# The last sample's attention output on VectorE and in idle score banks, in a four-layer conditioned kernel

## The chip, the cores and the metric

One core of a Trainium2 chip runs the whole program. The metric is the device time of one execution in microseconds (us), from the runtime, and the time before is the median of three executions. The profile is of a further execution, and its times run from the first instruction of the program. PE is TensorE, DVE is VectorE, ACT is ScalarE, POOL is GpSimd, and SP is the engine that issues the DMAs.

## The reference

Eight samples of 512 tokens by 256 channels pass through four layers, each conditioned on a vector per sample. Cut to what matters here, the fourth layer is:

```python
def _rmsnorm(x):
    return x * rsqrt(mean(x * x, axis=-1) + 1e-6)

def _ada_rmsnorm(x, t, gamma_w, beta_w):          # gamma, beta: per sample, per channel
    return (t @ gamma_w.T) * _rmsnorm(x) + (t @ beta_w.T)

x = x + a_alpha * (_attention(_ada_rmsnorm(x, t, ...)) @ W_o.T)      # 16 heads of 16 channels
h = _ada_rmsnorm(x, t, ...)
x = x + f_alpha * ((silu(h @ gate_w.T) * (h @ hidden_w.T)) @ out_w.T + out_b)   # 1024 hidden
```

The first three layers are a low-rank adapter, a gated MLP with quantised weights, and a layer norm.

## The kernel before

Everything is computed in float32. A product of two float32 tiles is made of three matmuls (`matmul3`, lines 81 to 83): high part by high part, low by high, high by low, where a low part is the value less its rounded high part.

The fourth layer runs as a pipeline over the samples. `body(b, ...)` has 32 steps, and each step of sample b's attention carries a piece of work of its neighbours. Each engine has its own `body`, and the order of its instructions is the order in which this code is written out; semaphores tie the engines together. `b - 1` is the sample whose attention has just ended: its output projection, second norm, gate, hidden and first half of the output matrix are computed in body b ("leave"). The second half of the output matrix of sample `b - 2` follows in body b as well ("leave_before"). After the eighth sample (`LAST` = 7) one more body runs, `body(NB, False, False, True, True)` with NB = 8. It has no attention beside it. This body and the four quarters behind it are the end of the program.

What the last body did before, by name:

- `mlp_out(6, 1, quarter)` for quarter 0 to 3, in steps 0 to 3 (`OUT_1`): the second half of the seventh sample's output product, 12 matmuls a quarter, into bank M[1]. `scale(6, 1, 1)` on DVE multiplies the bank by alpha into the buffer `scaled`, and POOL's `add_scaled` adds that to the residual `xres` (semaphore `x5_ready`), which SP then stores.
- `divide_heads` on DVE (lines 1717 and 1722) finishes the last heads at step 2. `out_transposes` (line 1236) turns them at step 4 (`OUT_T`), ACT's `split_o` (1570) makes the high parts, and DVE's `rest_o` (1729) the low ones.
- `project_o(7, i)` for i = 0, 1 in steps 5 and 6 (`WO`): the output projection, 12 matmuls for each half of the tokens, into bank M[i]. DVE's `scale(7, i, 0)` (1745) multiplies by alpha into `scaled`, and POOL's `add_scaled` (1890) adds to `xres` (semaphore `x4_ready`).
- `mean_squares_c` on ACT (1516), `rms_of_c` on POOL (1860, then the power at 1864), `normalise_c` on DVE (1665, two instructions a half, semaphore `c_xn`), `exit_transposes` on PE (1342), `modulate_c` on ACT (1531), and `round_c` on DVE (1680 the high part, and for the last sample 1683 the low part, semaphores `c_hi` and `c_lo`).
- POOL's `add_bias` (1897) adds the output bias over all four tiles of the sample, once both halves are normalised (`c_xn`).
- From step 13 on `mlp_in` and `mlp_out` of sample 7, which fill PE to the end.

`scaled` is half of the tile `xn_c`; the other half is also the buffer of the gate. So a write of `scaled`, or of the second half of `xn_c`, has to wait until POOL has read it. `S` and `ST` are the two pairs of PSUM banks of the attention scores; in the last body no scores are computed. The profile names `M` as fill_pair, `S` and `ST` as score_pair, and `T` and the others as bank.

Of the kernel before, what the change touches and what calls it, by code (L numbers as in the profile page):

```python
# [15 lines left out]
ALU = mybir.AluOpType  # L16
# [989 lines left out]
def transformer(k, stages):  # L1006
# [70 lines left out]

    OUT_1 = (0, 1, 2, 3)
    ENTRY_T, QK, V = (2, 3), (7, 8, 9, 10), (11, 12)
    OUT_T, WO, EXIT_T = 4, (5, 6), (11, 12)  # L1080
    ENTRY_FILL, OUT_FILL = (M[0], T), (T, M[0])
# [35 lines left out]
    with nc.Block() as block:  # L1117
# [108 lines left out]
        def _(pe):  # L1226
# [103 lines left out]
            def project_o(b, i):  # L1330
                pe.wait_ge(o_hi, b * 2 + 2)
                pe.wait_ge(o_lo, b * 2 + 2)
                claim(i, wo_scaled, b * 2 + i + 1)
                token_major(M[i], act_t, 2 * i, 1536, wo_mm)

# [28 lines left out]
            def mlp_out(b, half, quarter):  # L1364
# [13 lines left out]
                if quarter == 3:  # L1378
                    last.then_inc(out_mm, 1)

            def body(b, entry, attend, leave, leave_before):


                for step in range(STEPS):
# [38 lines left out]
                    if leave:  # L1423
                        if step == OUT_T:
                            out_transposes(b - 1, 0)
                            out_transposes(b - 1, 1)
                        if step in EXIT_T:
                            exit_transposes(b - 1, EXIT_T.index(step))
                    if leave_before and step in OUT_1:
                        mlp_out(b - 2, 1, OUT_1.index(step))  # L1430
                    if leave:
                        if step in WO:
                            project_o(b - 1, WO.index(step))
                        for name, half, n in unit(step):
                            if name == "out":
                                mlp_out(b - 1, half, n)
                            else:
                                mlp_in(b - 1, half, n, int(name == "hidden"))
# [61 lines left out]
        def _(act):  # L1500
# [84 lines left out]
            def body(b, entry, attend, leave, leave_before):  # L1585
                for step in range(STEPS):
# [21 lines left out]
                    if leave:  # L1608
                        if step == OUT_T:
                            split_o(b - 1, 0)  # L1610
                            split_o(b - 1, 1)
                        if step - 2 in WO:
                            mean_squares_c(b - 1, WO.index(step - 2))
                        if step in EXIT_T:
                            modulate_c(b - 1, EXIT_T.index(step))
                        for name, half, n in unit(step):
                            if name == "gate":
                                tanh(b - 1, half, n)
                        for name, half, n in unit(step - 1):
                            if name == "hidden":  # L1620
                                split_hidden(b - 1, half, n)
# [30 lines left out]
        def _(dve):  # L1652
# [7 lines left out]
            def normalise_c(b, half):  # L1660
                dve.wait_ge(c_rms, b * 2 + half + 1)
                wait(dve, hid_ready, b * 8)
                wait(dve, x5_ready, b * 2)
                for t in (2 * half, 2 * half + 1):
                    dve.tensor_scalar_mul(xn_c[:, t, :], k.xres[:, b, t * D:(t + 1) * D],
                                          rms_c[:, 2, t:t + 1]).then_inc(c_xn, 1)
# [66 lines left out]
            def scale(b, i, which):  # L1733

                if which == 0:
                    dve.wait_ge(alpha_in, (b + 1) * DMA)
                    dve.wait_ge(wo_mm, b * 2 + i + 1)
                    bank_i = M[i]

                    wait(dve, *((x4_ready, b * 2 + 1) if i else (x5_ready, b * 2)))  # L1740
                else:
                    dve.wait_ge(out_mm, b * 2 + i + 1)
                    bank_i = M[i]
                    wait(dve, *((x5_ready, b * 2 + 1) if i else (x4_ready, b * 2 + 2)))
                dve.tensor_tensor(scaled, bank_i[:, :].rearrange("p (t d) -> p t d", t=2),  # L1745
                                  alpha[:, b % 2, which, :].unsqueeze(1).to_broadcast([P, 2, D]),
                                  ALU.mult).then_inc((wo_scaled, out_scaled)[which], 1)

            def silu(b, half, i):
# [17 lines left out]
            def body(b, entry, attend, leave, leave_before):  # L1767
                for step in range(STEPS):
# [18 lines left out]
                    if leave_before:  # L1787
                        if step == 0:
                            times_hidden(b - 2, 1, 3)
                        if step == OUT_1[3] + 1:  # L1790
                            scale(b - 2, 1, 1)
# [7 lines left out]
                    if leave:  # L1799
                        if step == OUT_T:  # L1800
                            rest_o(b - 1, 0)
                            rest_o(b - 1, 1)
                        if step - 1 in WO:
                            scale(b - 1, WO.index(step - 1), 0)
                        if step in (9, 10):
# [41 lines left out]
        def _(pool):  # L1847
# [64 lines left out]
            def body(b, entry, leave, leave_before):  # L1912
                if leave_before:
                    add_scaled(b - 2, 1, out_scaled, x5_ready)
# [14 lines left out]
                if leave:  # L1929
                    for i in range(2):  # L1930
                        add_scaled(b - 1, i, wo_scaled, x4_ready)
                    for half in range(2):
                        rms_of_c(b - 1, half)
                    if b < NB:
                        for half in range(2):
# [93 lines left out]
```

## Time and profile before

| | before |
|---|---|
| median of 3 executions | 1136.5 us (1136.42 to 1136.93) |
| the profiled execution, its own time | 1136.61 us |
| its span, first to last instruction | 1134.8 us |
| PE busy | 1065.3 us, 94% |
| DVE, ACT, POOL busy | 714.8, 625.4, 377.7 us |
| mean granted TensorE clock | 0.992 of full speed |

The time is 1.8 us longer than the span: it takes in what lies around the program's instructions. The last body begins at about 1069.7 us of the span, where the last attention matmuls are issued.

### The profile page before, as it was taken

The numbers are of one execution on the slowest core, as the hardware profiler recorded it, in microseconds if no ns is written. First come the engines' busy times: TensorE is split into PE (matmuls) and PEld (weight loads), VectorE is DVE, ScalarE is ACT, GpSimd is POOL, SyncE is SP. The second block draws the span as 40 slices with busy tenths as digits, with TensorE's granted clock in tenths as the row PEclk, the third lists the DMA queues.
The fourth block names the chain that finished last, engine by engine and source line by source line (L and its number), as shares of the span: only waits on it lengthen the run. The fifth ranks groups of instructions, "written<-read, shape, count | busy, mean of one in ns | idle before, by whom it ended". The sixth has DMA issues, their size and how long they took to land.

```text
span 1134.8 us, 18673 instructions
## 1 busy us (share of the span) xinstructions
PE 1065.3 (94%) x6962; PEld 726.0 (64%) x6962; DVE 714.8 (63%) x1069; ACT 625.4 (55%) x979; POOL 377.7 (33%) x314
## 2 busy tenths in 40 slices
PE   5679999999998889999999999999999999989968
PEld 2137887787865435666676666666666666647768
DVE  1257877676477787666666666765676665674242
ACT  0126767767666566555646555655564565564431
POOL 0014467455440742313222412331421242132243
PEclk9999999999999999999999999999999999999989
DMA  9992111101311522211311221121131122100000
GB/s 328 406 272 76 38 38 38 38 19 38 94 51 44 174 80 76 78 39 47 125 44 38 91 76 51 66 75 39 47 129 41 47 89 71 48 11 2 20 10 19
DMA packets 50137, 88.36 MB, mean 78 GB/s; under 512 B 9144, under 2 KB 21432, under 8 KB 47808
## 3 DMA queue, kind: packets, MB, share of 16 engines
q1 hardware_dynamic: 45568, 82.97, 21.7%
q10 hardware_dynamic: 4480, 4.20, 1.5%
q8 instruction: 56, 0.92, 0.3%
q14 instruction: 33, 0.27, 0.1%
HBM read 63.79 MB, written 23.09 MB: 77 GB/s over the span
## 4 chain that ended last, share of the span: by engine, by line
PE 66%; DVE 3%; ACT 3%; issue 3%; POOL 1%; POOLq 0%; ACTq 0%; DVEq 0%
PE fill_pair L81 13%; PE bank L1312 11%; PE fill_pair L82 10%; PE fill_pair L83 10%; PE score_pair L1300 8%; PE score_pair L1281 5%; PE bank L1320 2%; ACT probs L1559 1%; PE score_pair L81 1%; PE score_pair L83 1%; PE score_pair L82 1%; DVE act_t_lo L1729 1%; PE bank L1342 1%; DVE maxes L1703 1%; PE bank L1236 1%
## 5 line engine op out<-in xcount | busy, mean ns | idle before, releaser
L1703 DVE TENSOR_REDUCE maxes<-score_pair 128x2 f32<-128x1024 f32 x238 | 291.6, 1226 | 193.4 <-PE score_pair L1281 192.5
L1559 ACT ACTIVATE probs<-score_pair 128x1024 f32<-128x1024 f32 x250 | 255.3, 1022 | 201.6 <-PE score_pair L1300 201.5
L1868 POOL TENSOR_TENSOR hid_lo<-full_c,hid_hi 128x512 fp32r<-128x512 f32 x64 | 83.2, 1300 | 267.2 <-ACT hid_hi L1582 267.2
L81 PE MATMUL fill_pair<-act_t_hi,wt_hi 128*128 128x256 f32 x512 | 156.9, 306 | 1.4 <-DVE act_t_hi L1680 1.4
L82 PE MATMUL fill_pair<-act_t_lo,wt_hi 128*128 128x256 f32 x512 | 145.3, 284 | 0.0
L83 PE MATMUL fill_pair<-act_t_hi,wt_lo 128*128 128x256 f32 x512 | 145.1, 283 | 0.0
L1312 PE MATMUL bank<-probs,v 128*32 128x512 f32 x1024 | 137.3, 608 | 0.3 <-ACT probs L1559 0.2
L81 PEld LDWEIGHTS fill_pair<-act_t_hi,wt_hi 128*128 128x128 f32 x512 | 98.2, 192 | 59.8 <-issue 57.1
L1300 PE MATMUL score_pair<-stack_q,stack_k 49*128 49x512 f32 x500 | 124.4, 494 | 6.4 <-ACT probs L1559 6.3
L81 PE MATMUL score_pair<-up_hi,h_hi 128*128 128x512 f32 x256 | 104.7, 409 | 1.3 <-POOL h_lo L893 1.3
L83 PE MATMUL score_pair<-up_hi,h_lo 128*128 128x512 f32 x256 | 100.3, 392 | 0.0
L82 PE MATMUL score_pair<-up_lo,h_hi 128*128 128x512 f32 x256 | 99.9, 390 | 0.0
L1281 PE MATMUL score_pair<-stack_k,stack_q 48*128 48x512 f32 x476 | 97.1, 404 | 2.7 <-DVE maxes L1703 1.3
L82 PEld LDWEIGHTS fill_pair<-act_t_lo,wt_hi 128*128 128x128 f32 x512 | 98.4, 192 | 0.0
L83 PEld LDWEIGHTS fill_pair<-act_t_hi,wt_lo 128*128 128x128 f32 x512 | 98.2, 192 | 0.0
L81 PE MATMUL fill_pair<-wt_hi,hid_hi 128*128 128x256 f32 x320 | 96.2, 301 | 0.0
L82 PE MATMUL fill_pair<-wt_lo,hid_hi 128*128 128x256 f32 x320 | 90.3, 282 | 0.0
L83 PE MATMUL fill_pair<-wt_hi,hid_lo 128*128 128x256 f32 x320 | 90.1, 282 | 0.0
L1890 POOL TENSOR_TENSOR xres<-xn_c,xres 128x512 f32<-128x512 f32 x32 | 40.9, 1280 | 144.3 <-DVE xn_c L1745 144.1
L1576 ACT ACTIVATE xn_c<-fill_pair 128x512 f32<-128x512 f32 x64 | 38.2, 596 | 85.5 <-PE fill_pair L83 69.7
L1300 PEld LDWEIGHTS score_pair<-stack_q,stack_k 49*128 49x128 f32 x500 | 46.9, 183 | 56.1 <-issue 18.4
L729 DVE SCALAR_TENSOR_TENSOR act_out<-score_pair,rms,gelu 128x512 f32<-128x512 f32 x64 | 47.9, 748 | 52.2 <-ACT gelu L557 39.2
(186 smaller groups left out, 2019.3 us busy)
## 6 DMA issues: line engine op xcount, KB each, us to landing
qk_scratch<-split SPq DMA_DIRECT2D x32, 512.0 KB, 2.8
stack_q<-qk_scratch SPq DMA_DIRECT2D x192, 64.0 KB, 2.2
stack_k<-qk_scratch SPq DMA_DIRECT2D x192, 64.0 KB, 2.2
stage<-wdd_t SPq DMA_DIRECT2D x8, 1024.0 KB, 9.4
stage<-wdu_t SPq DMA_DIRECT2D x8, 1024.0 KB, 11.7
xt<-x_t SPq DMA_DIRECT2D x8, 512.0 KB, 3.8
xres<-x SPq DMA_DIRECT2D x8, 512.0 KB, 5.3
wt_raw<-pieces SPq DMA_DIRECT2D x8, 512.0 KB, 4.2
```

Of the source, the lines that this page charges most:

```text
L81: pe.matmul(out, left[0], right[0], start=start, stop=False)
L82: pe.matmul(out, left[0], right[1], start=False, stop=False)
L83: return pe.matmul(out, left[1], right[0], start=False, stop=stop)
L729: dve.scalar_tensor_tensor(act_out[:, t % 2, g * 512:(g + 1) * 512], bank[2 * g][:, :], rms[:, b % 2, t:t + 1], gelu[:, g, :], ALU.mult, A ...
L1281: last = pe.matmul(pair[:, a, :], stack_q[g][r:r + 3 * DH, jj, t * P:(t + 1) * P], stack_k[g][r:r + 3 * DH, jj, :], start=True, stop=True)
L1300: last = pe.matmul(pair[:, a, :], stack_k[g][r:r + 3 * DH + 1, jj, t * P:(t + 1) * P], stack_q[g][r:r + 3 * DH + 1, jj, :], start=True, st ...
L1312: last = pe.matmul(PV[32 * j:32 * j + 32, :], v[:, t, VW * h:VW * h + 32], probs[:, t % 2, j, :], start=t == 0, stop=t == TT - 1)
L1559: act.activation(probs[:, t % 2, 2 * jj:2 * jj + 2, :], pair[:, :, :], ACT.Exp, scale=DH ** -0.5).then_inc(exp_ready, 1)
L1576: act.activation(gate, M[half][:, :], ACT.Tanh, scale=0.5).then_inc(tanh_ready, 1)
L1703: dve.tensor_reduce(out[:, :, 4 * jj + t], pair[:, :, :], axis=AX.X, op=ALU.max).then_inc(max_ready, 1)
L1868: pool.tensor_tensor(out, value, hi, ALU.subtract)\
L1890: pool.tensor_tensor(part, scaled.rearrange("p t d -> p (t d)"), part, ALU.add)\
```

## The change

It touches the last body (b = NB) only. For that body `OUT_T` moves from step 4 to 2 and `WO` from (5, 6) to (3, 4). Quarter 3 of the seventh sample's output product moves from step 3 to 5, behind the two projections, and 16 matmuls whose result nobody reads (`keep_busy`, into ST) follow it. The projection of the last sample goes to the score banks S. On DVE each `scale` of the projection is followed by the sum into `xres`, which POOL made before. POOL makes the seventh sample's sum between the statistics of the two halves, not at the body's start.

```diff
-    OUT_1 = (0, 1, 2, 3)
+    OUT_1 = lambda b: (0, 1, 2, 5) if b == NB else (0, 1, 2, 3)
+    WO_BANK = lambda b, i: S[:, i, :] if b == LAST else M[i]
-    OUT_T, WO, EXIT_T = 4, (5, 6), (11, 12)
+    OUT_T, WO = lambda b: 2 if b == NB else 4, lambda b: (3, 4) if b == NB else (5, 6)
+    EXIT_T = (11, 12)
...
             def project_o(b, i):
                 pe.wait_ge(o_hi, b * 2 + 2)
                 pe.wait_ge(o_lo, b * 2 + 2)
-                claim(i, wo_scaled, b * 2 + i + 1)
-                token_major(M[i], act_t, 2 * i, 1536, wo_mm)
+                if b < LAST:
+                    claim(i, wo_scaled, b * 2 + i + 1)
+                token_major(WO_BANK(b, i), act_t, 2 * i, 1536, wo_mm)
...
+            def keep_busy(count):
+                for _ in range(count):
+                    pe.matmul(ST[:, 0, 0:D], W[0][:, G_QKVO, 0:P], W[0][:, G_QKVO, 0:D],
+                              start=True, stop=True)
...
+                    if b == NB and step == OUT_1(b)[3]:
+                        keep_busy(16)
...
             def normalise_c(b, half):
                 dve.wait_ge(c_rms, b * 2 + half + 1)
                 wait(dve, hid_ready, b * 8)
-                wait(dve, x5_ready, b * 2)
+                if b < LAST or half:
+                    wait(dve, x5_ready, b * 2)
...
                 if which == 0:
-                    bank_i = M[i]
-                    wait(dve, *((x4_ready, b * 2 + 1) if i else (x5_ready, b * 2)))
+                    bank_i = WO_BANK(b, i)
+                    wait(dve, *((x4_ready, b * 2 + 1) if i else (x5_ready, b * 2 - (b == LAST))))
                 else:
...
+                    if (b, i) == (LAST - 1, 1):
+                        dve.wait_ge(x4_ready, NB * 2)
...
+                if b == LAST and which == 0:
+                    dve.wait_ge(wo_scaled, b * 2 + i + 1)
+                    part = k.xres[:, b, i * 512:(i + 1) * 512]
+                    dve.tensor_tensor(part, scaled.rearrange("p t d -> p (t d)"), part, ALU.add)\
+                       .then_inc(x4_ready, 1)
...
             def body(b, entry, leave, leave_before):
-                if leave_before:
+                if leave_before and b < NB:
                     add_scaled(b - 2, 1, out_scaled, x5_ready)
...
                 if leave:
-                    for i in range(2):
-                        add_scaled(b - 1, i, wo_scaled, x4_ready)
+                    if b < NB:
+                        for i in range(2):
+                            add_scaled(b - 1, i, wo_scaled, x4_ready)
                     for half in range(2):
                         rms_of_c(b - 1, half)
+                        if b == NB and half == 0:
+                            add_scaled(b - 2, 1, out_scaled, x5_ready)
```

DVE in the last body, from the division of the last heads to the second norm of the last sample, before (the semaphores that a row waits for stand in brackets):

```order
977 L1722 TENSOR_TENSOR heads<-bank,inverse 128x4x64 [waits inv_ready]
978 L1745 TENSOR_TENSOR xn_c<-fill_pair,alpha 128x512 [waits x5_ready,out_mm]
979 L1729 TENSOR_TENSOR act_t_lo<-bank,act_t_hi 128x512 [waits o_hi]
980 L1729 TENSOR_TENSOR act_t_lo<-fill_pair,act_t_hi 128x512 [waits o_hi]
981 L1745 TENSOR_TENSOR xn_c<-fill_pair,alpha 128x512 [waits x5_ready,wo_mm,alpha_in]
982 L1745 TENSOR_TENSOR xn_c<-fill_pair,alpha 128x512 [waits x4_ready,wo_mm,alpha_in]
983 L1665 TENSOR_SCALAR xn_c<-xres,rms_c 128x256 [waits x5_ready,hid_ready,c_rms]
```

The same place on DVE in the changed kernel, whose line numbers are some 15 higher (L1760 is `scale`, L1766 the new sum, L1679 the norm):

```order
977 L1736 TENSOR_TENSOR heads<-bank,inverse 128x4x64 [waits inv_ready]
978 L1743 TENSOR_TENSOR act_t_lo<-bank,act_t_hi 128x512 [waits o_hi]
979 L1743 TENSOR_TENSOR act_t_lo<-fill_pair,act_t_hi 128x512 [waits o_hi]
980 L1760 TENSOR_TENSOR xn_c<-score_pair,alpha 128x512 [waits x5_ready,wo_mm,alpha_in]
981 L1766 TENSOR_TENSOR xres<-xn_c,xres 128x512 [waits wo_scaled]
982 L1760 TENSOR_TENSOR xn_c<-score_pair,alpha 128x512 [waits x4_ready,wo_mm,alpha_in]
983 L1766 TENSOR_TENSOR xres<-xn_c,xres 128x512 [waits wo_scaled]
984 L1760 TENSOR_TENSOR xn_c<-fill_pair,alpha 128x512 [waits x4_ready,x5_ready,out_mm]
985 L1679 TENSOR_SCALAR xn_c<-xres,rms_c 128x256 [waits hid_ready,c_rms]
```

The seventh sample's scale has moved from ahead of the low parts to behind both sums of the last sample, and the two sums are new on this engine.

POOL from the seventh sample's sum to the bias of the last sample, before:

```order
246 L1890 TENSOR_TENSOR xres<-xn_c,xres 128x512 [waits out_sc]
247 L1884 TENSOR_TENSOR alpha_bias<-alpha,out_bias 128x256 [waits x4b_ready,alpha_in,t_params]
248 L1890 TENSOR_TENSOR xres<-xn_c,xres 128x512 [waits wo_scaled] x2
249 L1860 TENSOR_SCALAR rms_c<-rms_c 128x2 [waits c_ms]
250 L1864 TENSOR_TENSOR rms_c<-rms_c,mhalf 128x2 [waits c_xn,c_mse]
251 L1860 TENSOR_SCALAR rms_c<-rms_c 128x2 [waits c_ms]
252 L1864 TENSOR_TENSOR rms_c<-rms_c,mhalf 128x2 [waits c_xn,c_mse]
253 L1897 TENSOR_TENSOR xres<-xres,alpha_bias 128x1024 [waits c_xn,ab_ready]
```

The same place on POOL in the changed kernel (L1910 is `add_scaled`, L1880 and L1884 the statistics, L1917 the bias):

```order
246 L1904 TENSOR_TENSOR alpha_bias<-alpha,out_bias 128x256 [waits x4b_ready,alpha_in,t_params]
247 L1880 TENSOR_SCALAR rms_c<-rms_c 128x2 [waits c_ms]
248 L1884 TENSOR_TENSOR rms_c<-rms_c,mhalf 128x2 [waits c_xn,c_mse]
249 L1910 TENSOR_TENSOR xres<-xn_c,xres 128x512 [waits out_sc]
250 L1880 TENSOR_SCALAR rms_c<-rms_c 128x2 [waits c_ms]
251 L1884 TENSOR_TENSOR rms_c<-rms_c,mhalf 128x2 [waits c_xn,c_mse]
252 L1917 TENSOR_TENSOR xres<-xres,alpha_bias 128x1024 [waits c_xn,ab_ready]
```

Two of POOL's sums are gone, and the third stands between the first half's statistics and the second's.

## Rows read from the trace of the kernel before

**Rows 1.** The profile's page: busy time of PE, and the granted clock in 40 slices.
```profile
PE 1065.3 (94%) x6962; PEld 726.0 (64%) x6962; DVE 714.8 (63%) x1069; ACT 625.4 (55%) x979; POOL 377.7 (33%) x314
...
PEclk9999999999999999999999999999999999999989
```

**Rows 2.** The chain of waits in the last body: start us, us, what.
```profile
1082.19 1.28 POOL xres L1890
...
1089.60 1.74 DVE act_t_hi L1680
```

**Rows 3.** Timeline of PE: start us, us, what, and idle time before it with its releaser.
```profile
1074.09 0.28 PE L81 MATMUL fill_pair<-wt_hi,hid_hi 128*128 128x256 f32 x1
...
1075.53 0.28 PE L81 MATMUL fill_pair<-wt_hi,hid_hi 128*128 128x256 f32 x1
...
1076.96 0.60 PE L1236 MATMUL bank<-ident,heads 128*128 128x128 f32 x4
1077.40 0.60 PE L1236 MATMUL fill_pair<-ident,heads 128*128 128x128 f32 x4
1079.67 0.35 PE L81 MATMUL fill_pair<-wt_hi,act_t_hi 128*128 128x256 f32 x1 [1.67 <-DVE act_t_lo L1729]
...
1087.39 1.11 PE L1342 MATMUL bank<-ident,xn_c 128*128 128x128 f32 x4 [4.63 <-DVE xn_c L1665]
...
1092.15 0.55 PE L81 MATMUL fill_pair<-act_t_hi,wt_hi 128*128 128x256 f32 x1 [1.36 <-DVE act_t_hi L1680]
```

**Rows 4.** Timeline of DVE in the last body.
```profile
1073.14 0.42 DVE L1722 TENSOR_TENSOR heads<-bank,inverse 128x256 f32<-128x256 f32 x1
1077.16 0.69 DVE L1745 TENSOR_TENSOR xn_c<-fill_pair,alpha 128x512 f32<-128x512 f32 x1 [3.60 <-PE fill_pair L83]
...
1081.42 0.69 DVE L1745 TENSOR_TENSOR xn_c<-fill_pair,alpha 128x512 f32<-128x512 f32 x1 [1.90 <-PE fill_pair L83]
1083.60 0.69 DVE L1745 TENSOR_TENSOR xn_c<-fill_pair,alpha 128x512 f32<-128x512 f32 x1 [1.48 <-POOL xres L1890]
1086.72 0.61 DVE L1665 TENSOR_SCALAR xn_c<-xres,rms_c 128x256 f32<-128x256 f32 x2 [2.44 <-POOL rms_c L1864]
1087.94 0.62 DVE L1665 TENSOR_SCALAR xn_c<-xres,rms_c 128x256 f32<-128x256 f32 x2 [0.60 <-POOL rms_c L1864]
1089.60 1.73 DVE L1680 CAST act_t_hi<-full_c 128x512 fp32r<-128x512 f32 x1 [1.04 <-ACT full_c L1531]
1091.36 0.69 DVE L1683 TENSOR_TENSOR act_t_lo<-full_c,act_t_hi 128x512 fp32r<-128x512 f32 x1
```

**Rows 5.** Timeline of ACT in the last body: the mean squares of the first half.
```profile
1083.55 0.42 ACT L1516 ACTIVATE junk<-xres 128x256 bf16<-128x256 f32 x1 [4.86 <-POOL xres L1890]
...
1084.41 0.19 ACT L1516 ACTIVATION_READ_ACCUMULATOR junk<-xres 128x1 f32 x1
```

**Rows 6.** Timeline of POOL in the last body.
```profile
1082.19 1.27 POOL L1890 TENSOR_TENSOR xres<-xn_c,xres 128x512 f32<-128x512 f32 x1 [2.31 <-DVE xn_c L1745]
1084.37 1.26 POOL L1890 TENSOR_TENSOR xres<-xn_c,xres 128x512 f32<-128x512 f32 x1 [0.90 <-DVE xn_c L1745]
...
1085.98 0.71 POOL L1864 TENSOR_TENSOR rms_c<-rms_c,mhalf 128x2 f32<-128x2 f32 x1
1086.84 0.28 POOL L1860 TENSOR_SCALAR rms_c<-rms_c 128x2 f32<-128x2 f32 x1 [0.15 <-ACT junk L1516]
...
1088.70 2.35 POOL L1897 TENSOR_TENSOR xres<-xres,alpha_bias 128x1024 f32<-128x1024 f32 x1 [0.79 <-DVE xn_c L1665]
```

**Rows 7.** Two DVE lines (min/median/max ns, first and last start), and POOL's timeline beside their longest.
```profile
L860 DVE TENSOR_TENSOR b<-b,row x3: 2274/2283/4419, 126.9 to 144.4; 128x2048 f32<-128x2048 f32 x3
...
126.78 2.38 POOL L911 TENSOR_TENSOR xres<-xres,bu 128x1024 f32<-128x1024 f32 x1
...
L764 DVE TENSOR_SCALAR xres<-xres,mv,rstd x32: 399/406/1537, 147.2 to 411.1; 128x256 f32<-128x256 f32 x32
...
370.58 2.37 POOL L1868 TENSOR_TENSOR hid_lo<-split,hid_hi 128x1024 fp32r<-128x1024 f32 x1 [27.11 <-DVE hid_hi L1674]
```

**Rows 8.** Stretches of the last body: us, then PE, PEld, DVE, ACT, POOL busy, PEclk, DMA, GB/s.
```profile
1085.50:1092.15 6.65, 2.20 (x8) 1.45 (x9) 3.75 (x7) 3.05 (x8) 4.35 (x6) 0.50 0.00 1
1092.15:1095.75 3.60, 3.60 (x17) 3.60 (x18) 0.96 (x3) 0.60 (x1) 0.00 (x0) 0.50 0.00 0
```

More of the change, by code:

```diff
@@ L1423, in body @@
                     if leave:
-                        if step == OUT_T:
+                        if step == OUT_T(b):
                             out_transposes(b - 1, 0)
@@ L1428, in body @@
                             exit_transposes(b - 1, EXIT_T.index(step))
-                    if leave_before and step in OUT_1:
-                        mlp_out(b - 2, 1, OUT_1.index(step))
+                    if leave_before and step in OUT_1(b):
+                        mlp_out(b - 2, 1, OUT_1(b).index(step))
+                    if b == NB and step == OUT_1(b)[3]:
+                        keep_busy(16)
                     if leave:
-                        if step in WO:
-                            project_o(b - 1, WO.index(step))
+                        if step in WO(b):
+                            project_o(b - 1, WO(b).index(step))
                         for name, half, n in unit(step):
@@ L1608, in body @@
                     if leave:
-                        if step == OUT_T:
+                        if step == OUT_T(b):
                             split_o(b - 1, 0)
                             split_o(b - 1, 1)
-                        if step - 2 in WO:
-                            mean_squares_c(b - 1, WO.index(step - 2))
+                        if step - 2 in WO(b):
+                            mean_squares_c(b - 1, WO(b).index(step - 2))
                         if step in EXIT_T:
@@ L1789, in body @@
                             times_hidden(b - 2, 1, 3)
-                        if step == OUT_1[3] + 1:
+                        if step == OUT_1(b)[3] + 1:
                             scale(b - 2, 1, 1)
@@ L1799, in body @@
                     if leave:
-                        if step == OUT_T:
+                        if step == OUT_T(b):
                             rest_o(b - 1, 0)
                             rest_o(b - 1, 1)
-                        if step - 1 in WO:
-                            scale(b - 1, WO.index(step - 1), 0)
+                        if step - 1 in WO(b):
+                            scale(b - 1, WO(b).index(step - 1), 0)
                         if step in (9, 10):
```

## The prediction

> **What bounds the kernel now.** I began with the page. PE is busy 94% of the span and its granted clock is at 9 tenths or more in all slices but one near the end [rows 1], so over most of the program only less PE work would help, and this change adds PE work. What it can win lies where PE stands idle, so the timeline of the last body is read next. There PE waits three times: 1.67 us for the low parts of the heads, 4.63 us for the second norm, and 1.36 us for the rounding behind it [rows 3]. From 1092.15 us on PE runs the last sample's MLP, and that stretch to the end is the same in both kernels. So the whole question is when the matmul of 1092.15 can start, and at which clock. The chain of waits passes through POOL's sum at 1082.19 and through the cast at 1089.60 [rows 2], which says that the path there is in DVE, ACT and POOL and not in PE. Times below are of the profiled execution (span 1134.8, own time 1136.61, which is 0.11 above the median of 1136.5).
>
> **The transposes, two steps earlier.** The last heads are ready at 1073.14 + 0.42 = 1073.56 [rows 4]. Quarter 1 of the seventh sample's output ends where quarter 2 begins, at 1074.09. The transposes can be issued there and not at 1076.96 [rows 3]: 2.87 us earlier. From the first transpose to the first matmul of the projection it took 1079.67 - 1076.96 = 2.71 us [rows 3], through ACT and DVE, which have nothing else to do. So the projection starts at 1076.80. The quarter that stays between is hidden: eight transposes at 0.44 us for four (1076.96 to 1077.40) and twelve matmuls at 1.44 us (1074.09 to 1075.53) end at 1076.41 [rows 3]. PE then waits 0.4 us, not 1.67.
>
> **The projection and its sums.** The first scale ran 1.75 us behind the first matmul of the projection (1079.67 to 1081.42) [rows 3, 4]. New: 1078.55 to 1079.24. Then the sum on DVE. The trace has no such instruction in this place; the nearest is the subtraction at 1091.36, with the same shape and both inputs in SBUF, 0.69 us and 0.03 us behind the one before [rows 4]. Bounds: 0.69, and POOL's 1.27 for the very sum [rows 6]. I take 0.69, as the row is of the same engine. The first half's residual is ready at 1079.97. The second half's projection is done 1.44 us behind the first's, so its scale runs at 1079.99 and its sum ends at 1081.41. Before, POOL's two sums ended at 1083.46 and 1085.63 [rows 6], and the second scale stood 1.48 us waiting for the buffer `scaled` [rows 4]. From the first matmul to the last sum it was 1085.63 - 1079.67 = 5.96 us; now it is 1081.41 - 1076.80 = 4.61. That is 1.35 us on top of 2.87, so 4.22 us.
>
> **What is given back.** Quarter 3 runs behind the projections, from 1076.80 + 2.88 = 1079.68. Its scale ran 1.63 us behind its first matmul (1075.53 to 1077.16) [rows 3, 4], which would be 1081.31, but DVE is free at 1081.41 only; so 1081.44 to 1082.13. POOL's sum of it can start at 1082.21. ACT's squares of the first half began 0.09 us behind the residual and ended 1.05 us later (1083.55 to 1084.41 + 0.19) [rows 5, 6]: new, 1080.05 to 1081.10, and for the second half 1081.49 to 1082.54. POOL's statistics of the first half start at 1081.18 and take 0.28 us beside a busy DVE, a gap of 0.08, and 0.71 [rows 6]: they end at 1082.25. The seventh sample's sum follows at once, 1.27 us, to 1083.50. Only then come the second half's statistics, though their input was there at 1082.54. From the end of such a sum to the second norm it took 1086.72 - 1085.63 = 1.09 us [rows 4, 6], so the norm's last half runs at 1084.60 and ends 0.62 us later, at 1085.22. Before it ended at 1088.56 [rows 4]. Gain: 3.34 us. Put as a sum: 2.87 + 1.35 - 0.88, where 0.88 is the sum that now stands ahead of the second half's statistics (3.19 us from the residual to the norm, before 2.31).
>
> **The lock between DVE and POOL.** The rows show that some DVE instructions do not run beside POOL's. The sum at L860 has both inputs in SBUF and takes 2.28 us, but 4.42 where POOL's addition of 126.78 to 129.16 covers it, as long as if it had waited for that to end; L764, a scaling from SBUF, takes 0.41 us but 1.54 beside POOL's 370.58 to 372.95 [rows 7]. So the new sums on DVE could cost more than 0.69. Here POOL has nothing to run from 1073 to 1081.2, and the price is a few tenths at the most, for POOL's first statistic. The first half's norm is another matter: POOL's sum of the seventh sample gets in ahead of it at 1082.25, and the norm ends at about 1083.9 and not 1082.9. That is not on the path, as the second half's norm ends at 1085.22 anyway.
>
> The Trainium skill has this as a rule ("SBUF — State Buffer", section "Who interferes with whom"): a VectorE instruction with two inputs in SBUF, or a copy, cast or scaling from SBUF to SBUF, contends with a GpSimd instruction that reads SBUF, and who comes first holds the ports for its whole length. By that rule the change trades a POOL sum that blocks DVE for a DVE sum that blocks POOL; the trace agrees, with the two pairs of durations above. Without the rule the sum would be the same within 0.2 us.
>
> **From the norm to the MLP.** From the end of the norm's second half to the first MLP matmul it was 1092.15 - 1088.56 = 3.59 us. It is made of POOL's bias (starts 0.14 us behind the norm, 2.35 us), during which the cast of the first half does not get through: it stands from 1089.60 and takes 1.73 us, and ends 0.28 us behind POOL. Then 0.69 us for the low part [rows 4, 6]. In the changed kernel the bias starts at 1085.36, and the cast is ready between 1085.6 and 1086.1, still behind it. So the same 3.59 us hold, and the MLP starts at 1088.81, 3.34 us earlier. Were the cast first on the ports, the low part would be blocked instead, for about the same time.
>
> **The clock and the 16 matmuls.** The clock went to its lower level (1.2 of 2.4 GHz) at 1085.5, after 2.7 us without a matmul (PE's wait began at 1087.39 - 4.63 = 1082.76) [rows 3], and stayed there to 1095.75, so that 17 matmuls of the MLP took 3.60 us [rows 8]; at 0.12 us each (1.44 for twelve) they would take 2.04. So 1.56 us are lost there. The 16 matmuls cost 16 x 0.12 = 1.9 us, from 1081.1 to 1083.1, while PE would wait for the norm, which lets it go on at 1083.9: nothing. Without that cover they would cost those 1.9 us. Behind them PE has two sets of transposes and waits of about 0.8, 1.1 and 2.4 us. The trace has no such pattern. Bounds: the clock never falls (1.56 us more gain), or it falls late and stays low as long as here, 10.25 us, all of it in the MLP: (10.25 - 3.60) x (1 - 0.12 / 0.212) = 2.9 us less gain. Between these I take the stretch as before, 3.6 us in the MLP, because the busy share up to the MLP is not much better than in the row (two sets of transposes in 5.7 us against two in 6.65). So 0.
>
> **Sum.** 1136.61 - 3.34 = 1133.27, and 0.11 less against the median: 1133.2 us.
>
> **Rivals.** *The clock stays full.* For it: the longest wait of PE shrinks from 4.63 to about 2.4 us. Against it: the row's clock fell after 2.7 us, and busy time is thin. Time: 1133.2 - 1.56 = 1131.6. The Trainium skill says ("TensorE: Matmul & The Clock Gate", section "What's actually happening") that activity lifts the throttle and idleness brings it back; by it either outcome is possible here.
> *The cast gets through.* If the first half's cast and low part both get ahead of POOL's bias, the MLP starts at about 1085.7 + 0.42 + 0.03 + 0.69 + 0.1 = 1086.9, and the time is 1131.3. For it: the norm's first half could end early, at 1082.9. Against: the bias is released 0.14 us behind the second norm, and both instructions must be in before.
> *The gain is lost in the low clock.* The upper bound above: 1133.2 + 2.9 = 1136.1, no change. A partial case lies at 1134.5 to 1135.5.
> *Slower.* The clock falls already while the projections run, as PE waited for the low parts just ahead, and stays low into the MLP. Then the 36 matmuls of projections and quarter 3, on which POOL's sum and so the second norm now hang, cost 36 x 0.092 = 3.3 us more, which eats the gain, and a low MLP adds up to 2.9: 1139.4. It decides from the point where the clock is low for all 36 and for 2.3 us more of loss behind. Against it: at 1079.67 the clock was full in spite of a wait of 1.67 us [rows 3], and now that wait is 0.4.
>
> **How the numbers follow.** Chances: the forecast 0.60 (its own range 1132.5 to 1134.1: the sum that may cost more, half a microsecond of the clock either way), clock full 0.12, cast through 0.07, gain lost or partly lost 0.15, slower 0.06. A run tells 0.2% (2.3 us) from no change, so faster means under 1134.2. Faster: 0.60 + 0.12 + 0.07 less a tail of 0.03, so 0.76. Same 0.18, slower 0.06. The range from 1131.3 to 1135.0 leaves out the slower case, about half of the lost one, and small tails below.
>
> **What would show it.** In the changed profile: first transposes of the heads at 1074.1, the projection at 1076.8, sums of 0.69 us on DVE that end near 1080.0 and 1081.4, POOL's sum between its statistics at 1082.2, the second norm's end at 1085.2, the MLP's first matmul at 1088.8, and some 17 MLP matmuls at the low clock. I am wrong if the wait ahead of the MLP is not ended by the cast and the low part, if the sums take over 1 us, or if the clock's low stretch covers much more or none of the MLP.

## The result, and the profile after

| | before | after |
|---|---|---|
| median | 1136.5 us (1134.75 to 1136.93, 9 runs) | 1133.06 us (1131.66 to 1134.85, 9 runs) |
| ratio, 95% interval | | 0.9972 [0.9964, 0.998] |
| profiled execution, own time and span | 1136.61, 1134.8 us | 1131.66, 1129.8 us |

The changed kernel's median is 3.4 us lower, and the interval of the ratio lies clear of 1. The forecast was 1133.2 us.

The page of the changed kernel, PE's busy time and the granted clock in 40 slices:

```profile
PE 1064.7 (94%) x6978; PEld 726.8 (64%) x6978; DVE 717.6 (64%) x1071; ACT 625.3 (55%) x979; POOL 375.0 (33%) x312
...
PEclk9979999999999999999999999999999999999999
```

PE is as busy as before, although 16 matmuls were added. The slice near the end that showed a lower digit in [rows 1] shows 9 tenths now. The 7 near the start belongs to a low stretch of this one execution, far ahead of the change.

The two profiled spans differ by 5.0 us and the medians by 3.4 us. Where does the rest come from? The last attention matmuls are issued ahead of everything that the change touches, so they can serve as a fixed point. Here they are in PE's timeline of the kernel before, and then what follows them in that of the changed kernel (start, duration, and in brackets the wait ahead and what ended it; `issue` there means that the profile shows no releaser):

```profile
1069.68 0.64 PE L1312 MATMUL bank<-probs,v 128*32 128x512 f32 x4
```

```profile
1068.03 0.64 PE L1316 MATMUL bank<-probs,v 128*32 128x512 f32 x4
...
1072.43 0.60 PE L1240 MATMUL bank<-ident,heads 128*128 128x128 f32 x4
1072.86 0.60 PE L1240 MATMUL fill_pair<-ident,heads 128*128 128x128 f32 x4
...
1075.13 0.35 PE L81 MATMUL score_pair<-wt_hi,act_t_hi 128*128 128x256 f32 x1 [0.24 <-DVE act_t_lo L1743]
...
1078.07 0.28 PE L81 MATMUL fill_pair<-wt_hi,hid_hi 128*128 128x256 f32 x1
...
1079.51 2.08 PE L1389 MATMUL score_pair<-wt_hi 128*128 128x256 f32 x16
1082.50 0.66 PE L1347 MATMUL bank<-ident,xn_c 128*128 128x128 f32 x4 [0.92 <-DVE xn_c L1679]
1084.36 0.63 PE L1347 MATMUL bank<-ident,xn_c 128*128 128x128 f32 x4 [1.20 <-ACT full_c L1544]
1087.34 0.55 PE L81 MATMUL fill_pair<-act_t_hi,wt_hi 128*128 128x256 f32 x1 [2.35 <-DVE act_t_hi L1694]
```

So 1.65 us of the shorter span had been gained ahead of the change (1069.68 to 1068.03). Across the twelve profiles this point lies anywhere from 1068.03 to 1071.97, with the same instructions ahead of it. The distances behind it repeat to 0.03 us wherever the code is the same. From here on every time is therefore also given as a distance from that first attention matmul, and steps are compared by those.

What PE shows: the wait for the low parts fell from 1.67 to 0.24 us, and the wait of 4.63 us ahead of the second norm's transposes [rows 3] has become 16 spare matmuls and a wait of 0.92 us. The wait of 1.20 us between the two sets of transposes is as before. The wait for the rounding has grown from 1.36 to 2.35 us: the low part of the first half is now the last thing that PE lacks. The first matmul of the MLP stands at a distance of 19.31, where it stood at 22.47 (1092.15 - 1069.68). That is 3.16 us.

DVE's timeline of the changed kernel, same columns:

```profile
1076.88 0.69 DVE L1760 TENSOR_TENSOR xn_c<-score_pair,alpha 128x512 f32<-128x512 f32 x1 [1.90 <-issue]
1077.61 0.69 DVE L1766 TENSOR_TENSOR xres<-xn_c,xres 128x512 f32<-128x512 f32 x1
1078.43 0.69 DVE L1760 TENSOR_TENSOR xn_c<-score_pair,alpha 128x512 f32<-128x512 f32 x1
1079.16 0.69 DVE L1766 TENSOR_TENSOR xres<-xn_c,xres 128x512 f32<-128x512 f32 x1
1079.98 0.69 DVE L1760 TENSOR_TENSOR xn_c<-fill_pair,alpha 128x512 f32<-128x512 f32 x1
1080.72 1.72 DVE L1679 TENSOR_SCALAR xn_c<-xres,rms_c 128x256 f32<-128x256 f32 x2
1083.13 0.62 DVE L1679 TENSOR_SCALAR xn_c<-xres,rms_c 128x256 f32<-128x256 f32 x2 [0.68 <-POOL rms_c L1884]
1084.25 2.27 DVE L1694 CAST act_t_hi<-full_c 128x512 fp32r<-128x512 f32 x1 [0.51 <-ACT full_c L1544]
1086.55 0.69 DVE L1697 TENSOR_TENSOR act_t_lo<-full_c,act_t_hi 128x512 fp32r<-128x512 f32 x1
```

And POOL's:

```profile
1079.52 0.38 POOL L1880 TENSOR_SCALAR rms_c<-rms_c 128x2 f32<-128x2 f32 x1 [7.19 <-ACT junk L1529]
1079.98 0.71 POOL L1884 TENSOR_TENSOR rms_c<-rms_c,mhalf 128x2 f32<-128x2 f32 x1
1080.75 1.27 POOL L1910 TENSOR_TENSOR xres<-xn_c,xres 128x512 f32<-128x512 f32 x1
1082.11 0.19 POOL L1880 TENSOR_SCALAR rms_c<-rms_c 128x2 f32<-128x2 f32 x1
1082.38 0.71 POOL L1884 TENSOR_TENSOR rms_c<-rms_c,mhalf 128x2 f32<-128x2 f32 x1
1083.88 2.34 POOL L1917 TENSOR_TENSOR xres<-xres,alpha_bias 128x1024 f32<-128x1024 f32 x1 [0.80 <-DVE xn_c L1679]
```

The reader is to see three pairs. DVE's two sums (L1766) take 0.69 us each. POOL is idle beside the first, and beside the second it has only its statistic of 1079.52, which began after the sum. DVE's norm of the first half starts at 1080.72 and takes 1.72 us instead of 0.62, because POOL's sum runs from 1080.75 to 1082.02. And the cast starts at 1084.25 and ends at 1086.52, 0.30 us behind POOL's bias (1083.88 to 1086.22), as the cast of 1089.60 ended behind the bias of 1088.70 before [rows 4, 6].

The chain of waits of the changed kernel (start, duration, what) names the same two:

```profile
1080.72 1.74 DVE xn_c L1679 x2
...
1084.25 2.28 DVE act_t_hi L1694
```

The second of them sets the time. The first is hidden in the main: on DVE the cast follows the second norm, which ends at 1083.75, and POOL's bias starts at 1083.88. With an earlier first norm the cast could start 0.1 us ahead of the bias at best, and the low part would stand behind it. No run takes away this block alone, so what it costs here is not shown; once the bias is held back it costs 1.10 us (experiment 5). Last, the windows around the start of the MLP (busy time and instructions of PE, PEld, DVE, ACT, POOL, then the granted clock, DMA share, GB/s):

```profile
1083.16:1086.98 3.82, 0.63 (x4) 0.42 (x4) 3.28 (x4) 2.04 (x4) 2.34 (x1) 1.00 0.16 54
1087.34:1090.40 3.06, 3.06 (x14) 3.06 (x15) 0.93 (x2) 0.12 (x1) 0.00 (x0) 0.50 0.00 0
1090.40:1106.00 15.60, 15.60 (x125) 15.01 (x124) 5.51 (x8) 4.45 (x8) 5.15 (x4) 1.00 0.01 1
```

The clock stayed full through both sets of transposes and fell at 1086.98, near the end of the wait of 2.35 us. The MLP ran 3.06 us at the lower level (1.2 GHz), where it had run 3.60 us [rows 8]. From the MLP's first matmul to the end of the span it is 42.51 us, before 42.63.

### The profile page after: what moved, and what is told of

Same layout as the page of the kernel before. It is cut to its first block, busy times and chain, and to the rows that moved or that the text cites. A ratio compares the mean times of both kernels' runs of the same rounds, so it can differ in the third digit from the quotient of the medians.

```text
span 1129.8 us, 18705 instructions
## 1 busy us (share of the span) xinstructions
PE 1064.7 (94%) x6978; PEld 726.8 (64%) x6978; DVE 717.6 (64%) x1071; ACT 625.3 (55%) x979; POOL 375.0 (33%) x312
## 4 chain that ended last, share of the span: by engine, by line
PE 65%; issue 3%; DVE 3%; ACT 3%; POOL 1%; POOLq 0%; ACTq 0%; DVEq 0%
PE fill_pair L81 13%; PE bank L1316 11%; PE fill_pair L82 10%; PE fill_pair L83 10%; PE score_pair L1304 8%; PE score_pair L1285 5%; PE bank L1324 2%; ACT probs L1572 1%; PE score_pair L81 1%; PE score_pair L83 1%; PE score_pair L82 1%; DVE maxes L1717 1%; DVE act_t_lo L1743 1%; PE bank L1347 1%; PE bank L419 1%
## 5 line engine op out<-in xcount | busy, mean ns | idle before, releaser
L1910 POOL TENSOR_TENSOR xres<-xn_c,xres 128x512 f32<-128x512 f32 x30 | 38.4, 1280 | 136.5 <-DVE xn_c L1760 136.2
```

The source lines that it names most:

```text
L1910: pool.tensor_tensor(part, scaled.rearrange("p t d -> p (t d)"), part, ALU.add)\
```

## The experiments

All ten, with the distances from the last attention matmuls to three points, and how long the MLP ran at the lower clock in the profile. The ratio is to the kernel before, run beside each: its median there was 1136.18 us for no_fill, pool_sums, dve_sums and bias_late, 1137.21 for before_bias_late, seventh_late, both and both_warm, and 1136.48 for the last two. Kernels of different groups are better compared by ratio. The distances and the low clock are of one execution each.

| kernel | median us | ratio [95%] | norm of half 2 ends | MLP starts | span ends | low clock on the MLP |
|---|---|---|---|---|---|---|
| before | 1136.5 | | 18.87 | 22.47 | 65.1 | 3.60 |
| after | 1133.06 | 0.9972 [0.9964, 0.998] | 15.71 | 19.31 | 61.8 | 3.06 |
| no_fill | 1132.89 | 0.9972 [0.9963, 0.9982] | 15.70 | 19.31 | 61.8 | 3.37 |
| pool_sums | 1134.78 | 0.999 [0.9981, 0.9998] | 17.15 | 20.75 | 64.1 | 5.35 |
| dve_sums | 1135.93 | 0.9997 [0.9986, 1.0007] | 17.67 | 21.27 | 64.1 | 4.06 |
| bias_late | 1130.3 | 0.9952 [0.994, 0.9965] | 15.73 | 17.49 | 58.8 | 0.00 |
| before_bias_late | 1135.84 | 0.9992 [0.9983, 1.0] | 18.87 | 21.17 | 64.4 | 5.02 |
| seventh_late | 1131.74 | 0.9957 [0.9944, 0.997] | 14.79 | 18.39 | 60.9 | 3.41 |
| both | 1128.8 | 0.993 [0.9916, 0.9943] | 14.80 | 16.39 | 57.6 | 0.00 |
| both_warm | 1128.18 | 0.993 [0.9917, 0.9943] | 14.81 | 16.38 | 57.6 | 0.00 |
| both_no_fill | 1130.19 | 0.995 [0.9935, 0.9965] | 14.79 | 16.37 | 58.9 | 3.00 |
| bias_late_no_fill | 1132.76 | 0.9964 [0.9951, 0.9977] | 15.72 | 17.48 | 60.8 | 5.17 |

My theory was the prediction's: 3.16 us come from an earlier projection and from DVE's sums, less POOL's sum between the statistics, and the 16 matmuls and the clock give nothing. The first rival: the 16 matmuls are what made it faster, through the clock. The second: the lock between DVE and POOL is no lock, so the cast is long for another reason.

**1. Without the 16 matmuls (no_fill).** The changed kernel, less:

```diff
-                    if b == NB and step == OUT_1(b)[3]:
-                        keep_busy(16)
```

> The changed kernel without the 16 matmuls that nobody reads. My theory: they lie in a wait of PE and cost nothing, and they do not hold the clock up as far as the MLP, so the time is that of the changed kernel, 1133.1 us within 0.6, and from the last attention matmuls to the MLP's first matmul it is 19.3 us as there. Rival, the matmuls are what keeps the clock's low stretch short: then the low stretch falls on more of the MLP than the 3.05 us of the changed kernel's profile, up to some 6 us, and the time is 1134.0 to 1134.5.

The median is 1132.89 us beside 1133.06, and the MLP starts at the same distance, 19.31. PE waits 2.82 us in the place of the 16 matmuls. The window of the MLP's low stretch in this kernel:

```profile
1088.13:1091.50 3.37, 3.37 (x16) 3.37 (x17) 0.93 (x2) 0.43 (x1) 0.00 (x0) 0.50 0.00 0
```

So 3.37 us of the MLP are low and not 3.06. The matmuls did act on the clock, but where it costs nothing: without them it fell at 1084.67, in time for the second set of transposes, and the whole low stretch is twice as long.

```profile
1084.67:1091.50 6.83, 4.46 (x20) 4.12 (x21) 3.98 (x4) 1.79 (x4) 2.34 (x1) 0.50 0.00 1
```

The second set of transposes takes 1.09 us here and 0.63 in the changed kernel, and PE then waits 1.89 us for the cast and the low part and not 2.35. The matmuls cost nothing and bring nothing that the times can tell. The first rival falls.

**2. POOL makes the sums again (pool_sums).** The changed kernel with DVE's sum taken out of `scale` and, on POOL:

```diff
-                    if b < NB:
-                        for i in range(2):
-                            add_scaled(b - 1, i, wo_scaled, x4_ready)
+                    for i in range(2):
+                        add_scaled(b - 1, i, wo_scaled, x4_ready)
```

> The changed kernel with POOL again making the two sums of the last sample, everything else as changed. By my sum the second norm then ends 1.5 us later and the distance from the last attention matmuls to the MLP's first matmul grows from 19.3 to 20.8 us; time 1134.6. Rival, the earlier transposes and the spare banks are the whole gain and the engine of the sums is of no account: 19.3 us and 1133.1.

The MLP starts 1.44 us later (20.75 beside 19.31). DVE's scales in this kernel:

```profile
1080.84 0.69 DVE L1760 TENSOR_TENSOR xn_c<-score_pair,alpha 128x512 f32<-128x512 f32 x1 [1.91 <-issue]
1083.03 0.69 DVE L1760 TENSOR_TENSOR xn_c<-score_pair,alpha 128x512 f32<-128x512 f32 x1 [1.50 <-POOL xres L1905]
```

The second scale stands 1.50 us for POOL to read `scaled`, the wait of 1.48 us of [rows 4]. The span ends 2.3 us later, as the low clock takes 5.35 us of the MLP on top. This kernel still has the earlier projection and POOL's sum between the statistics, and starts its MLP 1.72 us ahead of the kernel before (22.47 - 20.75). The earlier projection by itself was not run.

**3. DVE's sums alone (dve_sums).** The kernel before, its order kept, with the new sum in `scale` and POOL's two sums under `if b < NB:`.

> The kernel before with one edit, the two sums of the last sample on DVE; the order on PE and the banks as before. By my sum 1.35 us are gained: from the last attention matmuls to the MLP 22.47 - 1.35 = 21.1 us, time 1135.1. Rival, that the sums on DVE only pay together with the moved steps: 22.4 us, time 1136.5. If DVE's sums are blocked by POOL's sum of the seventh sample, which stands at the start of the body here, they are not seen at 0.7 us.

DVE's sums and POOL's first statistic in this kernel:

```profile
1083.78 0.69 DVE L1751 TENSOR_TENSOR xres<-xn_c,xres 128x512 f32<-128x512 f32 x1
...
1085.33 0.69 DVE L1751 TENSOR_TENSOR xres<-xn_c,xres 128x512 f32<-128x512 f32 x1
```

```profile
1085.69 0.38 POOL L1865 TENSOR_SCALAR rms_c<-rms_c 128x2 f32<-128x2 f32 x1 [4.17 <-ACT junk L1516]
```

The MLP starts 1.20 us earlier (21.27 beside 22.47). The ratio cannot be told from 1: 0.9997 [0.9986, 1.0007]. The clock is low for 4.06 us of the MLP, and the end of the span comes 0.97 us earlier, so a fifth of the 1.20 is lost to the clock. This term is plain in the trace and too small for the times.

**4. The bias behind both low parts (bias_late, before_bias_late).** POOL's bias in the last body waits until DVE has rounded both halves, so it cannot stand beside the cast:

```diff
                 pool.wait_ge(c_xn, b*4 + 4)
+                if b == LAST:
+                    pool.wait_ge(c_lo, b * 2 + 2)
```

> The changed kernel with one wait more: POOL's output bias of the last sample starts only when both halves' low parts are made. If the shared ports of DVE and POOL are what delays the first cast (2.27 us in the changed kernel's profile), it takes 0.42 us, the MLP starts 1.85 us earlier, 17.5 us behind the last attention matmuls, and the time is 1131.2. Rival, the cast's length has another cause, such as ACT writing its input at that time: the cast stays at 2.3 us, and the time at 1133.1.

> The kernel before with the late bias alone. If the shared ports delay the first cast there too (1.73 us from 1089.60), it takes 0.42 us, the low part ends at 1090.75 and the MLP starts at about 1090.85, 1.3 us earlier than the 1092.15 of before: from the last attention matmuls 22.47 - 1.3 = 21.2 us, time 1134.9 if the clock's low stretch is as before. Rival, that the second half's chain is the longer one there: less than 0.5 us.

The first half's cast and low part of bias_late, and where the bias went:

```profile
1085.53 0.43 DVE L1694 CAST act_t_hi<-full_c 128x512 fp32r<-128x512 f32 x1 [0.51 <-ACT full_c L1544]
1085.99 0.69 DVE L1697 TENSOR_TENSOR act_t_lo<-full_c,act_t_hi 128x512 fp32r<-128x512 f32 x1
```

```profile
1088.68 2.40 POOL L1919 TENSOR_TENSOR xres<-xres,alpha_bias 128x1024 f32<-128x1024 f32 x1 [4.31 <-DVE act_t_lo L1697]
```

The same cast takes 0.43 us and not 2.27, and the MLP starts 1.82 us earlier (17.49 beside 19.31). In the kernel before it is 1.30 us. The second rival falls: POOL's instruction is the reason. The Trainium skill says ("SBUF — State Buffer", section "Who interferes with whom") that who issues first has the shared ports for a whole instruction while the other blocks; this pair, 2.27 us beside POOL's bias and 0.43 us without it, agrees.

PE's wait ahead of the MLP is 0.52 us now, and the clock does not fall at all:

```profile
1086.78:1100.00 13.22, 13.22 (x102) 12.52 (x103) 6.64 (x10) 4.51 (x10) 5.96 (x4) 1.00 0.00 1
```

That is worth 1.2 us more (MLP's first matmul to the end 41.3 us beside 42.51): the span ends 3.0 us earlier for a wait that shrank by 1.82. In the kernel before, the late bias alone pays less than its wait: before_bias_late starts its MLP 1.30 us earlier and ends 0.7 us earlier, with 5.02 us of low clock, and the interval of its ratio reaches 1.

**5. POOL's sum of the seventh sample out of the way (seventh_late, both, both_warm).** The seventh sample's last scale on DVE moves between the two roundings, POOL's sum of it behind the bias, and the norm no longer waits for it:

```diff
-                        if step == OUT_1(b)[3] + 1:
+                        if step == OUT_1(b)[3] + 1 and b < NB:
                             scale(b - 2, 1, 1)
+                        if step == EXIT_T[1] and b == NB:
+                            dve.wait_ge(c_xt, NB * 2)
+                            scale(b - 2, 1, 1)
...
-                        if b == NB and half == 0:
-                            add_scaled(b - 2, 1, out_scaled, x5_ready)
...
                     add_bias(b - 1)
+                    if b == NB:
+                        add_scaled(b - 2, 1, out_scaled, x5_ready)
```

The output scale of the last sample's first half also waits until POOL has read the buffer. `both` is this and the late bias; `both_warm` adds 8 and 4 spare matmuls behind the two sets of transposes.

> The changed kernel with the seventh sample's scale on DVE and its sum on POOL moved behind the last sample's norm (DVE between the two roundings, POOL behind the bias). My theory: the sum between POOL's statistics delays the second norm by 1.0 us, so the norm's last half ends 1.04 us earlier, POOL's bias too, and the MLP starts 18.3 us behind the last attention matmuls and not 19.3; time 1132.0. Rival, the second half's statistics hang on something else, such as ACT's squares: no more than 0.2 us.

> Late bias and late seventh sum together. Then only the first half's norm is on the path, and it is no longer blocked by POOL's sum: cast and low part by 2.8 us earlier than in the changed kernel, the MLP starts 16.5 us behind the last attention matmuls. With the clock's low stretch off the MLP, as the late bias alone had it, the time is 1128.9; with it on as in the changed kernel, 1130.2. Rival, the two share one gain: 1130.3, as the late bias alone.

> Both, and 8 and 4 matmuls more that nobody reads behind the two sets of transposes of the norm. They lie in PE's waits and should cost nothing. If the clock falls in some executions of the kernel without them, this one is up to 1.3 us faster and its times spread less; if it stays full there anyway, the same, 1128.9; if they get in the way of the MLP's first matmul, 0.5 us slower.

In seventh_late the norm of the second half and the MLP come 0.92 us earlier (18.39 beside 19.31). The first norm, no longer beside POOL's sum, takes 0.62 us and not 1.72; the gain of 0.92 is the sum's own place in POOL's queue, since the second norm waits for POOL's statistic and not for the first norm. In DVE's timeline the cast is still long:

```profile
1083.16 0.61 DVE L1679 TENSOR_SCALAR xn_c<-xres,rms_c 128x256 f32<-128x256 f32 x2 [0.86 <-POOL rms_c L1889]
1084.10 2.45 DVE L1694 CAST act_t_hi<-full_c 128x512 fp32r<-128x512 f32 x1 [0.33 <-ACT full_c L1544]
```

It started 0.18 us behind POOL's bias (1083.92 to 1086.26) and ended 0.29 us behind its end. `both` starts the MLP at 16.39, 1.10 us ahead of bias_late. That is what the block had added to the first norm (1.72 - 0.62): with the bias out of the way the cast hangs on the first norm, so the block that was hidden in the changed kernel is then the next thing on the path. The span ends at 57.6; the median of 1128.8 us, ratio 0.993 [0.9916, 0.9943], lies 4.3 us under the changed kernel's, and the two intervals do not overlap. The extra matmuls of both_warm, on a clock that is full already in the profile, bring nothing: the same ratio.

**6. The two again without the 16 matmuls (both_no_fill, bias_late_no_fill).** In the changed kernel the 16 matmuls were of no account. Are they, where the waits behind them are short?

> Late bias and late seventh sum, without any matmul that nobody reads. The MLP starts 16.4 us behind the last attention matmuls as with them. PE then waits about 2 us for the norm, then 1.1 and 0.5 us around the transposes. Theory: with the waits so short the 16 matmuls still do nothing most of the time: 1128.8 within 0.5. Rival, they hold the clock full here, as it was full throughout the MLP in both kernels with late bias that had them: low stretch of some 3 us on the MLP in the profile, and 1130.0.

> The late bias without the 16 matmuls. The longest wait of PE, for the norm, is now 3.2 us. Theory: here the clock falls, so the gain of the late bias shrinks from 2.8 to about 1.8 us: low stretch of 2 to 4 us on the MLP in the profile, 1131.3. Rival, the 16 matmuls are of no account in any of these kernels: no low stretch on the MLP, 1130.3.

PE around the transposes in `both`:

```profile
1080.83 2.08 PE L1389 MATMUL score_pair<-wt_hi 128*128 128x256 f32 x16
1082.75 0.63 PE L1347 MATMUL bank<-ident,xn_c 128*128 128x128 f32 x4
1084.58 0.63 PE L1347 MATMUL bank<-ident,xn_c 128*128 128x128 f32 x4 [1.20 <-ACT full_c L1544]
1085.73 0.36 PE L81 MATMUL fill_pair<-act_t_hi,wt_hi 128*128 128x256 f32 x1 [0.52 <-issue]
```

And in both_no_fill:

```profile
1084.60 0.66 PE L1347 MATMUL bank<-ident,xn_c 128*128 128x128 f32 x4 [1.73 <-DVE xn_c L1677]
...
1087.60 0.55 PE L81 MATMUL fill_pair<-act_t_hi,wt_hi 128*128 128x256 f32 x1 [0.52 <-issue]
```

The first MLP matmul takes 0.36 us in the one and 0.55 in the other: here the clock had fallen, and it stayed low for 3.00 us. The spans end at 57.6 and 58.9, 1.3 us apart, though the MLP starts at the same distance. The medians are 1128.8 and 1130.19; their two intervals against the kernel before overlap, so the clock in the traces carries this more than the times do. With the late bias alone the difference in the profiles is larger: 0.00 and 5.17 us of low clock, ends at 58.8 and 60.8, medians 1130.3 and 1132.76. But against the kernel before beside each the ratios are 0.9952 and 0.9964, and these intervals overlap too. So that the fill keeps the clock full rests on one profile of each of four kernels; the times point the same way and do not settle it. For bias_late_no_fill I had expected the clock to fall, and it did, for longer than expected. For both_no_fill I had expected the fill to be of no account, and the profile and the median of 1130.19 speak against that.

## Why the prediction was right

**The earlier projection.** Forecast 2.87 us. The projection starts at a distance of 7.10 where it had started at 9.99: 2.89. PE's wait ahead of it was 0.24 us and not 0.4.

**The sums on DVE.** Forecast 0.69 each and 1.35 us in all. The duration held. From the projection's first matmul to the last sum it was 5.96 us and is 4.72 (1075.13 to 1079.85), so 1.24 and not 1.35. The 0.11 is a gap: the second scale, which writes the buffer that the sum has just read, starts 0.13 us behind that sum's end (1078.30 to 1078.43), and I had let it follow at once. The third scale has the same gap (1079.85 to 1079.98), though PE's last matmul for it began at 1079.39 and took 0.28 us, so the gap does not come from PE. A sum that reads what the scale has just written starts 0.04 us behind it (1077.57 to 1077.61). Done alone the sums were worth 1.20 (dve_sums), undone 1.44 (pool_sums).

**What is given back.** Forecast 0.88 us, from the last residual to the second norm 3.19 us and before 2.31. It was 3.28 (1079.85 to 1083.13), so 0.97. Two things came later than forecast and met at the start of POOL's sum (1080.75): POOL's statistics, which ended at 1080.69, as the first took 0.38 us beside DVE's sum where I had taken 0.28, and the seventh sample's scale, which ended at 1080.67 behind two gaps of 0.13. The prediction had allowed a few tenths for the first and nothing for the gaps. Undone, this term gave 0.92 us (seventh_late).

**The sum of the steps** is 2.89 + 1.24 - 0.97 = 3.16 us, forecast 3.34. The two terms that were mis-sized lie 0.2 us off together. The forecast's first norm was blocked as said (1.72 us for two instructions), and ended at 1082.44, 1.3 us ahead of the second norm. The reason that I gave for its being off the path was not the whole one: the cast of the first half does hang on the first norm, as the chain of waits shows, and what hides the block is POOL's bias, which the second norm lets go. With the bias held back the block cost 1.10 us (bias_late against `both`).

**From the norm to the MLP.** Forecast the same 3.59 us, with the cast behind the bias. It was 1087.34 - 1083.75 = 3.59. The rival in which the cast gets through did not happen by itself; bias_late made it happen, and gave 1130.3 us where the rival said 1131.3. The clock was also full in it, which the rival had not counted.

**The 16 matmuls cost nothing.** Right, by no_fill: the MLP starts at the same distance without them.

**The clock.** Forecast 3.6 us low on the MLP and 17 matmuls; it was 3.06 us and 14 matmuls. By [rows 8] that would be (3.60 - 3.06) x (1 - 0.12 / 0.212) = 0.23 us of gain; the MLP's stretch became 0.12 shorter (42.63 to 42.51). With the 3.16 of the steps the end of the span moved by 3.28, where 3.34 was forecast. That this term came out near nothing was in good part luck. I took the stretch of before because the busy share up to the MLP looked much the same, and that did not hold: the clock stayed full through both sets of transposes and fell only at 1086.98, in the wait behind them, and the whole low stretch was 3.4 us (1086.98 to 1090.40) where it had been 10.25. Most of it happened to lie on the MLP. In the other kernels between nothing and 5.35 us of the MLP was low, which by 0.43 us for each is up to 1.6 us less and 0.8 us more than was forecast. It did not move the time here, but it matters for the next step: in bias_late, where this last wait is short, the clock did not fall.

**The fourth rival, slower,** needed a low clock over the projections. It was full there: PEclk is 1.00 from 1075.13 to 1079.80, while the 36 matmuls of the projections and quarter 3 ran.

Open: what shifts the fixed point by up to 3.9 us between executions. The traces place it in about the first 430 us (the first `move_v` of the program comes at 425.0 to 428.9, and from there to the fixed point it is 643.0 to 643.1 us in every profile). The clock goes with a part of it. In four profiles (pool_sums, dve_sums, both_no_fill, bias_late_no_fill) PEclk is 0.57 to 0.60 from 394 to 402 us, with PE busy throughout, and their fixed point lies at 1071.2 or later; in the other eight it is 0.87 to 1.00, and the point lies at 1069.7 or earlier. Whether the low clock is the cause was not tested.

## What to carry to other kernels

Where a core has one stage with waits at its end, read which instruction ends the last of them and what runs beside it on POOL: here a bias addition that nobody needed for long cost 1.8 us, and holding it back brought the end of the profiled span forward by 3.0 us, nearly as much as the whole change. Then look at what was hidden behind it: the blocked norm, hidden before, was worth 1.10 us next. Spare matmuls changed nothing with a long wait behind them and went with a full clock where the waits were short, so take the long wait away first and decide on the filler after. Compare two traces from a fixed point just ahead of the change, as the spans alone would have put the change at 5.0 us and not 3.3.

## What the runs showed of the hardware

- The 16 spare matmuls (1.9 us) changed little on the MLP with a wait of 2.35 us behind them (3.06 against 3.37 us low there, 3.4 against 6.83 in all). The clock was full with them and fell without them where the waits behind them were shorter, in one profile each (0.00 against 3.00 us low on the MLP in `both`, with waits of 1.20 and 0.52 us, and 0.00 against 5.17 with the late bias, with waits of 0.92, 1.20 and 0.52). The Trainium skill says ("TensorE: Matmul & The Clock Gate", section "What's actually happening") that activity releases the throttle and idleness sets it; these pairs agree.
- The MLP's stretch to the end took 41.2 to 41.3 us at the full clock, 42.5 with 3.0 to 3.4 us low, and 43.2 to 43.4 with 5.0 to 5.4 us low: about 0.4 us for each low microsecond, as [rows 8] gave (0.43).
- POOL's tiny instruction of 128x2 took 0.19 us alone and 0.38 beside a sum on DVE with two inputs in SBUF, and ended 0.05 us behind that sum (1079.90 and 1079.85 in the changed kernel, 1086.07 and 1086.02 in dve_sums). So POOL, too, is held up by DVE.
- On DVE, a scale that writes the buffer that the sum ahead of it has read starts 0.13 us behind that sum, and a sum that reads what the scale has written 0.04 us behind that scale.
- A `TENSOR_SCALAR` on DVE from SBUF with a scale per partition blocks too: two of them took 1.72 us with POOL's sum beside the second, and 0.62 without (seventh_late).
